# Broadcast of attention logits and reciprocals through a DRAM scratch in a four-layer graph kernel

**Profile.** One profiled execution on the slowest core, in us unless ns is written; L12 is line 12 of the kernel. 1 busy time (PEld: TensorE's weight loads), 2 busy tenths in 40 slices (PEclk: granted clock), 3 DMA queues, 4 the chain that ended last, 5 costly groups with the idle time before them and its releaser, 6 DMA issues.

```text
span 2600.1 us, 64265 instructions
## 1 busy us (share of the span) xinstructions
PE 2509.9 (97%) x21569; PEld 2313.4 (89%) x21569; DVE 2204.7 (85%) x8352; ACT 2107.7 (81%) x5836; POOL 1307.7 (50%) x2279
## 2 busy tenths in 40 slices
PE   4899999999999999999999999999999999999985
PEld 3789999999999999999999999999999999999864
DVE  5588888888888888888888888888888888988874
ACT  3788888888888888888888888888888888888853
POOL 4545555555455455455455455555545545545431
PEclk9999999999999999999999999999999999999987
DMA  4000000000000000000000000000000000000000
GB/s 135 1 2 16 12 18 18 10 18 18 10 18 18 10 18 18 10 18 18 9 18 18 14 14 18 17 11 18 18 10 18 18 10 18 18 9 14 9 9 13
DMA packets 41287, 44.29 MB, mean 17 GB/s; under 512 B 2816, under 2 KB 40448, under 8 KB 40832
## 3 DMA queue, kind: packets, MB, share of 16 engines
q1 hardware_dynamic: 40816, 39.14, 4.7%
q10 hardware_dynamic: 144, 1.05, 0.1%
HBM read 23.40 MB, written 16.78 MB: 15 GB/s over the span
## 4 chain that ended last, share of the span: by engine, by line
PE 92%; ACT 2%; DVE 2%; issue 2%; POOL 1%; SPq 1%; DMA 0%; DVEq 0%; ACTq 0%; POOLq 0%
PE pA L1119 15%; PE pB L1226 14%; PE pB L1119 10%; PE pB L1193 9%; PE pE L1119 7%; PE pC L1119 7%; PE pF L1347 4%; PE pF L1119 3%; PE pF L1360 2%; PE pA L1334 2%; PE pE L1110 2%; PE pE L1425 2%; PE pC L1269 2%; PE pA L1186 2%; PE pE L1410 1%
## 5 line engine op out<-in xcount | busy, mean ns | idle before, releaser
L707 ACT ACTIVATE F_s_t<-F_s_t,F_m 128x128 f32<-128x128 f32 x1024 | 318.9, 396 | 0.0
L496 POOL TENSOR_TENSOR C_hid_low<-C_hid_t,C_hid_high 128x512 fp32r<-128x512 f32 x64 | 83.5, 1304 | 452.9 <-ACT C_hid_high L573 452.9
L1226 PE MATMUL pB<-wout_high,B_h_high 128*128 128x258 f32 x1024 | 307.5, 300 | 1.7 <-DVE B_h_low L926 1.0
L1226 PE MATMUL pB<-wout_low,B_h_high 128*128 128x258 f32 x1024 | 290.5, 284 | 0.0
L1226 PE MATMUL pB<-wout_high,B_h_low 128*128 128x258 f32 x1024 | 289.2, 282 | 0.0
L1193 PE MATMUL pB<-probs,whs 128*128 128x128 f32 x2048 | 279.6, 280 | 1.9 <-ACT wh L647 1.1
L1193 PEld LDWEIGHTS pB<-probs,whs 128*128 128x128 f32 x2048 | 251.0, 193 | 3.5 <-issue 3.0
L1119 PE MATMUL pA<-wh_high,A_hT_high 128*128 128x512 f32 x512 | 224.2, 438 | 5.1 <-POOL wh_low L398 5.1
L490 POOL TENSOR_TENSOR B_h_low<-B_e,B_h_high 128x512 fp32r<-128x512 f32 x128 | 164.3, 1284 | 89.0 <-ACT B_h_high L640 89.0
L1226 PEld LDWEIGHTS pB<-wout_high,B_h_high 128*128 128x128 f32 x1024 | 193.8, 189 | 10.3 <-DVE B_h_low L926 1.6
L1119 PE MATMUL pA<-wh_low,A_hT_high 128*128 128x512 f32 x512 | 202.8, 396 | 0.0
(11 more groups left out here) (269 smaller groups left out, 9789.2 us busy)
## 6 DMA issues: line engine op xcount, KB each, us to landing
xs<-in_x SPq DMA_DIRECT2D x64, 256.0 KB, 2.7
out_x<-xs SPq DMA_DIRECT2D x64, 256.0 KB, 2.1
probs<-in_a_heads ACTq DMA_DIRECT2D x1, 1024.0 KB, 5.4
F_pT<-in_w_heads SPq DMA_DIRECT2D x2, 512.0 KB, 7.2
xs<-in_w_out SPq DMA_DIRECT2D x1, 1024.0 KB, 9.8
F_s_t<-in_wijT SPq DMA_DIRECT2D x1, 512.0 KB, 5.8
C_h_t<-in_a_out SPq DMA_DIRECT2D x1, 256.0 KB, 10.0
D_q_t<-in_w SPq DMA_DIRECT2D x1, 256.0 KB, 7.0
```

Of the source, the lines that this page charges most:

```text
L707: last = act.activation(F_s_t[:, s, h, :], F_s_t[:, s, h, :], ACT.Exp, scale=-1.0, bias=F_m[:, s, h:h + 1])
L1226: last = pe.matmul(pB[:, 0, 0:D + 2], a, w[:, k, :], start=(k == 0 and i == 0), stop=(k == KH - 1 and i == 2))
```

**Starting point.**

| what | before |
|---|---|
| time, median of three | 2607.76 us |
| span of the profiled execution | 2600.1 us |
| granted TensorE clock, mean | 0.989 |
| TensorE (PE) busy | 2509.9 us, 97%, 21569 matmuls |
| VectorE (DVE) busy | 2204.7 us, 85%, 8352 |
| ScalarE (ACT) busy | 2107.7 us, 81%, 5836 |
| GpSimd (POOL) busy | 1307.7 us, 50%, 2279 |
| DMA | 44.29 MB, mean 17 GB/s |
| chain of waits that ended last | PE 92%, ACT 2%, DVE 2%, issue 2% |

**Task.**

```python
def _gat_heads(x, adj, W, a):            # first layer: 4 heads, then 1 head
    Wh = jnp.einsum('bnf,hfo->bhno', x, W)
    f1 = jnp.einsum('bhno,ho->bhn', Wh, a[:, :O])      # own logit
    f2 = jnp.einsum('bhno,ho->bhn', Wh, a[:, O:])      # neighbour's logit
    e = f1[:, :, :, None] + f2[:, :, None, :]
    e = jnp.where(e > 0, e, LEAKY_ALPHA * e)
    e = jnp.where(adj[None, None] > 0, e, NEG_INF)
    attn = jax.nn.softmax(e, axis=-1)
    return jnp.einsum('bhnm,bhmo->bhno', attn, Wh)
...
# second layer: eight heads, softmax(q k^T), the sum divides the head's output
# fourth layer: one head, e = att_self + swapaxes(att_neigh, 1, 2), as above
x = x + _L0_gnn_ref(relu(ln(x))); x = x + _L1_gnn_ref(relu(ln(x)))
x = x + _L2_gnn_ref(relu(ln(x))); x = x + _L3_gnn_ref(relu(ln(x)))
```

**Change tried.** The neighbours' logits are written to a DRAM scratch and read back as a line that every partition gets. In A the eight logit columns are put in front of the 1,024 projection columns, and the 1,032 columns are projected in three parts of 344; GpSimd adds each node's own logit to the line. In C and E the leaky ReLU takes the line and the own logit as its bias. In F the reciprocals take the same way. All five lists of steps are new, SyncE gets one of its own, and the projections of A have three slots (of one graph each) instead of two.

```diff
+        FC = 2 * H0
+        THIRD = (FC + HD) // 3
-        whs = sb("whs", [P, G, H0, D])
+        SLOTS = 3
+        whs = sb("whs", [P, SLOTS, FC + HD])
+        A_line = nc.dram_tensor("A_line", [GRAPHS, P * H0], F32, kind="Internal").ap()
...
+            def A_store(g, p, s):
+                done(sp, "A_whc_f", g)
+                sp.dma_start(A_line[g].rearrange("(m h) -> m h", h=H0), whs[:, g % SLOTS, H0:FC]).then_inc(S[f"A_store{s}"], 16)
+            def A_row(g, p, s):
+                sp.wait_ge(S[f"A_store{s}"], 16 * (p + 1))
+                before(sp, "A_e", g - G + 1)
+                sp.dma_start(A_row_t[:, s, :], wide(A_line[g])).then_inc(S[f"A_row{s}"], 16)
+            def C_store(p):
+                both(sp, "B_whc", p)
+                    sp.dma_start(C_line[p].rearrange("(g m) -> m g", g=G), wh2[:, :, D + 1]).then_inc(S["C_store"], 16)
+            def C_row(p):
+                sp.wait_ge(S["C_store"], 16 * (p + 1))
+                before(sp, "C_leaky", p)
+                sp.dma_start(C_row_t[:, :], wide(C_line[p])).then_inc(S["C_row"], 16)
...
+            def F_row(p):
+                sp.wait_ge(S["F_store"], 16 * (p + 1))
+                before(sp, "F_on", p)
+                sp.dma_start(F_rT_t[:, :], F_line[p].unsqueeze(1).to_broadcast([HPC, DH, P * G * K])).then_inc(S["F_row"], 16)
...
-            def split_in_three(chain, f, f3, rest):
...
-            def F_fcopy(p):
...
-            def A_fleft(p):
...
-            def A_fright(p):
...
+            def A_e(g, p, s):
+                pool.wait_ge(S[f"A_row{s}"], 16 * (p + 1))
+                before(pool, "A_pT", g - G + 1)
+                row = A_row_t[:, s, :].rearrange("p (m h) -> p h m", h=H0)
+                own = whs[:, g % SLOTS, 0:H0].unsqueeze(2).to_broadcast([P, H0, P])
+                pool.tensor_tensor(A_l[:, s, :, :], row, own, ALU.add).then_inc(S["A_e"], 1)
...
-            def A_fround(p):
...
-                act.activation(pA[:, s, :], pA[:, s, :], ACT.Prelu, alpha=SLOPE_L0).then_inc(S["A_leaky"], 1)
+                act.activation(e, e, ACT.Prelu, alpha=SLOPE_L0).then_inc(S["A_leaky"], 1)
...
-                        last = act.activation(one, one, ACT.Prelu, bias=own[:, s, :], alpha=slope)
+                        last = act.activation(t[:, s, :], row[:, s * P:(s + 1) * P], ACT.Prelu, bias=own[:, s, :], alpha=slope)
...
-            def A_frest(p):
...
-            def F_fTc(p):
...
-            def F_rTc(p):
...
-                dve.tensor_tensor(pF[:, 0, :], pF[:, 0, :], F_rT_t[:, :], ALU.mult).then_inc(S["F_on"], 1)
+                dve.tensor_tensor(o, o, F_rT_t[:, :].rearrange("p (n g c) -> p c g n", g=G, c=K), ALU.mult).then_inc(S["F_on"], 1)
...
-            def A_f(p):
...
-            def A_wh_hi(g, p, s):
...
-            def A_wh_lo(g, p, s):
...
-            def A_s(g, p, s):
...
+            def A_wh(part):
+                def step(g, p, s):
+                    cols, bank = third(part, s)
+                    done(pe, "A_low", p)
...
+                    split_project(bank, A_hT, s, [w[:, :, cols] for w in wh_hl]).then_inc(S["A_wh_" + part], 1)
...
-            def C_fT(p):
...
-            def C_s(p):
...
-            def F_fT(p):
...
-            def F_rT(p):
...
-            def E_fT(p):
...
-            def E_s(p):
...
+SP_ORDER = """
+A_store.1:1 x_load:8 C_row:3 x_store:7 A_row.0:1 A_row.1:1 F_store:5 F_row:5 E_store:6 E_row:6 A_store.0:0 C_store:2
+""".split()
```

More of the change, by code:

```diff
@@ L40 @@
[L40 to L44, removed]
@@ L82, in gnn_stack @@
     F3 = w_l3.shape[1]
-    QUAD = 32
+    FC = 2 * H0
+    THIRD = (FC + HD) // 3
+    assert 3 * THIRD == FC + HD and THIRD > FC + D
     SCALE = float(DH) ** -0.5
@@ L96, in gnn_stack @@
         ident = sb("ident", [P, P])
[L97 to L102, removed]
         adj_i = sb("adj_i", [P, P], I32)
@@ L180, in gnn_stack @@
         F_pT = sb("F_pT", [P, G, HEADS_L1, P])
-        F_m, F_sum, F_rec = (sb(n, [P, G, HEADS_L1]) for n in ("F_m", "F_sum", "F_rec"))
+        F_m = sb("F_m", [P, G, HEADS_L1])
+        F_sum, F_rec = (sb(n, [P, HPC, G, K]) for n in ("F_sum", "F_rec"))
         wk_w, F_rT_t = sb("wk_w", [P, K, D]), sb("F_rT_t", [P, K * W])
-        F_f3, F_frest_t = sb("F_f3", [P, P], BF16), sb("F_frest_t", [P, G * HEADS_L1])
-        F_fT_t = sb("F_fT_t", [P, P], BF16)
         F_oT = high_low("F_oT", [P, K * W])
@@ L294, in gnn_stack @@
         LOADED = 16 * len(loads)
-        ZEROED = 15
-        BUILT = ZEROED + 11
+        ZEROED = 3
+        BUILT = ZEROED + 1
         WA_DOTS, WOUT_DOTS, W3_DOTS = 2 * K * H0, 2 * KH, 2 * K
-        ADJ_READY = 8 + 2 * (P // QUAD)
-        RSTD_OPS, FCOPY_OPS, RT_OPS = 2, 4, 2
+        ADJ_READY = 5
+        RSTD_OPS = 2
         BIASES = WA_DOTS + WOUT_DOTS + W3_DOTS
@@ L310, in wh_part, with third @@
         def wh_part(t, c):
-            return t[:, c, :, :].rearrange("p h d -> p (h d)")
+            if t is wh_w:
+                return t[:, c, :, :].rearrange("p h d -> p (h d)")
+            return t[:, c, FC:FC + HD]
+        THIRDS = {"f": (slice(0, THIRD), 0, 0), "m": (slice(THIRD, 2 * THIRD), 1, 0), "l": (slice(2 * THIRD, 3 * THIRD), 1, 1)}
+        def third(part, s):
+            cols = THIRDS[part][0]
+            return cols, pA[:, THIRDS[part][1 + s], 0:THIRD]
         def flat(t):
@@ L341, in _ @@
                 sp.dma_start(dst, src).then_inc(weights_loaded, 16)
-            for p in range(2, PAIR_SLOTS):
-                if p == STAGED.start:
-                    sp.wait_ge(wout_lows, 2)
+            for p in range(2, STAGED.start):
                 sp.wait_ge(x_loaded, 16 * p)
                 load(p)
[L347 to L351, removed]
@@ L352, in _, with staged_loads, x_load @@
-            for p in range(PAIRS - PAIR_SLOTS, PAIRS):
-                sp.wait_ge(stored, 16 * p)
-                store(p)
+            def staged_loads():
+                sp.wait_ge(wout_lows, 2)
+                for p in range(STAGED.start, PAIR_SLOTS):
+                    sp.wait_ge(x_loaded, 16 * p)
+                    load(p)
+            def x_load(p):
+                if p + PAIR_SLOTS < PAIRS:
+                    sp.wait_ge(stored, 16 * (p + 1))
+                    sp.wait_ge(x_loaded, 16 * (p + PAIR_SLOTS))
+                    load(p + PAIR_SLOTS)
@@ new lines, in C_store, with E_store @@
+            def C_store(p):
+                both(sp, "B_whc", p)
+                with nc.allow_non_contiguous_dma(reason="one logit of every node"):
+                    sp.dma_start(C_line[p].rearrange("(g m) -> m g", g=G), wh2[:, :, D + 1]).then_inc(S["C_store"], 16)
[3 more added lines that the diff above has]
+                sp.dma_start(C_row_t[:, :], wide(C_line[p])).then_inc(S["C_row"], 16)
+            def E_store(p):
+                done(sp, "E_hc", p)
+                with nc.allow_non_contiguous_dma(reason="one logit of every node"):
+                    sp.dma_start(E_line[p].rearrange("(g m) -> m g", g=G), E_h_t[:, :, F3 + 1]).then_inc(S["E_store"], 16)
@@ new lines, in E_row, with F_store @@
+            def E_row(p):
+                sp.wait_ge(S["E_store"], 16 * (p + 1))
+                before(sp, "E_leaky", p)
+                sp.dma_start(E_row_t[:, :], wide(E_line[p])).then_inc(S["E_row"], 16)
+            def F_store(p):
+                done(sp, "F_recip", p)
+                sp.dma_start(F_line[p].rearrange("j (n q) -> n j q", q=G * K), F_rec[:, :, :, :].rearrange("p j g c -> p j (g c)"))\
+                    .then_inc(S["F_store"], 16)
+            def F_row(p):
+                sp.wait_ge(S["F_store"], 16 * (p + 1))
+                before(sp, "F_on", p)
+                at_first(p, sp, other_lows, WIJ)
+                sp.dma_start(F_rT_t[:, :], F_line[p].unsqueeze(1).to_broadcast([HPC, DH, P * G * K]))\
+                    .then_inc(S["F_row"], 16)
@@ L355, in _ @@
+            rounds(sp, SP_ORDER, {
+                "x_store": store, "x_load": x_load, "A_store.0": A_store[0], "A_store.1": A_store[1],
+                "A_row.0": A_row[0], "A_row.1": A_row[1], "C_store": C_store, "C_row": C_row,
+                "E_store": E_store, "E_row": E_row, "F_store": F_store, "F_row": F_row,
+            }, {("A_store.0", 3): staged_loads})
             sp.wait_ge(stored, 16 * PAIRS)
@@ L373, in _ @@
                                pattern=[[-1, P]], channel_multiplier=1).then_inc(consts_built, 1)
[L374 to L392, removed]
             def wh_low():
@@ L426, in rstd @@
                 return step
-            def split_in_three(chain, f, f3, rest):
[L430 to L438, removed]
-                        both(pool, "B_whc", p)
-                    else:
-                        done(pool, "E_hc", p)
-                    pool.tensor_tensor(part(0), f, zero, ALU.add).then_inc(signal, 1)
-                    pool.wait_ge(signal, FCOPY_OPS * p + 1)
-                    pool.tensor_tensor(frest, f, part(0), ALU.subtract).then_inc(signal, 1)
```

(125 more changed lines are left out.)

202 lines of the change are left out of this document (63 added, 139 removed).

**Forecast.** TensorE was taken to bound the kernel: 1.86 us a pair saved, less 0.1 for switches, about 1.75 net, 112 us over 64 pairs. 2607.8 - 112 + 5 for waits gave about 2500 us, between 2470 and 2560.

**Effect.** Change in run time: +27.0%.

The changed kernel took 3311.97 us (median of 4 runs, 3301.06 to 3321.82) against 2608.55 us for the kernel before on the same chip: ratio 1.2702, 95% interval 1.2673 to 1.2731. The profiled execution took 3310.08 us, its span is 3308.3 us.

The account below looks back on a forecast made before the run.

Parts of the forecast that it names:

- TensorE as the limit: Whole kernel: TensorE, busy for all of 400 us at full clock, bounds it, so its work per pair counts.
- The step that failed: Filling and draining: DMA round trips replace serial chains of copies, transposes and products of about the same length.
- 5 us for all new waits: Whole kernel: the other engines keep up with a period some 4.5% shorter, with some waits, 5 us in all.
- the slower side that was named: A: one store and return open on TensorE each round, 5.4 us against 1.75 saved, 2840 us; chance of slower 0.15.
- The gain of 1.75 us a pair: TensorE: 1.86 us a pair of products and transposes goes, two more switches may cost 0.1; 112 us over 64 pairs.
- The size of the new products: Projection in A: 344 columns should cost 0.16 us, so 36 products replace 24 at 5.8 us for 5.8 us.
- Filling and draining: Start and end of the kernel: both stay alike, as the round trips match the replaced chains in length.
- instead of falling: VectorE (DVE), 88% busy before: it loses five small steps.

**Why the prediction was wrong.**

**The main cause.** Twice a round, for C and for E, the change stores 256 single logits of 4 bytes side by side in DRAM. Such a store took 8.35 us with nothing beside it, and 1.87 us when the same 256 pieces lay 64 bytes apart. Until it has landed, what is issued behind it on SyncE's queue comes late as well. With the stores spread and each line still waiting for its store (the lines then taken from a weight vector of the same size) the kernel took 2620.95 us instead of 3311.97.

**TensorE as the limit.** The prediction took TensorE to stay the limit. It did not: it idled 8.5 us of each 49.2 us round, which over 64 pairs is 544 us of the 703 us lost. About 5 us were before the transpose of E's probabilities and 3.3 us before the transposes of D. Its own work, which was to shrink, took 40.7 us a round. With the stores spread, and TensorE's list the same, it took 37.5 us (971.5 us busy in 1000, a round of 38.6 us). That is 3.2 us more a round, about 200 us over 64 pairs, and the trace shows one cause for it, the clock: after such waits the granted clock fell to 0.50, and 258-column products began 0.21 us apart instead of 0.12. From 1000 to 2000 us its mean was 0.91, with the stores spread 1.00. The Trainium skill, TensorE: Matmul & The Clock Gate, section Part 1: The HAM clock gate, says that the clock has two levels and that activity decides between them; the trace agrees, with 0.50 after idle time and 1.00 in steady work.

**The step that failed.** It read: the DMA round trips replace serial chains of copies, transposes and products of about the same length. So they had no price in the sum beyond 5 us for all new waits. Only the slower side that was named had one, 2.7 us for each transfer, taken from a 256 KB load of x. No row that it went by timed the chains or a small store. The chains of the kernel before, on ScalarE, from the copy of the logits to the leaky ReLU that uses them:

```profile
1396.59 0.39 ACT L729 ACTIVATE E_h_t<-pE 128x260 f32<-128x260 f32 x1
1403.84 0.39 ACT L647 ACTIVATE wh<-pB 128x258 f32<-128x258 f32 x1 [1.38 <-PE pB L1226]
1404.77 0.59 ACT L663 ACTIVATE pE<-pE,E_h_t 128x128 f32<-128x128 f32 x2
1407.86 0.59 ACT L663 ACTIVATE pC<-pC,wh 128x128 f32<-128x128 f32 x2
```

From the end of the copy they took 7.8 us for E (1396.98 to 1404.77) and 3.6 us for C. Between the same two steps the changed kernel took 13.2 us for E and 15.3 us for C, and in these the stores of only 1 KB took 9.7 and 9.1 us until the line could be fetched. With the stores spread it was still 7.3 us for E and 10.7 us for C. So the lengths were never alike for C, and for E only without the slow store. Bytes say nothing on such a store; the count and the place of its pieces do.

**Waiting for a store, or standing behind it.** With the lines of C and E read at once from a weight vector, without waiting for their stores, the kernel took 3076.88 us, and with all four lines read so 3073.73 us (one run each). So most of the loss stayed. In the second of these E's line was issued 0.4 us behind E's store, needed nothing of it, and was used only 10 us later, after ScalarE had waited for it. With the stores spread the same line landed 3.0 us after its issue (median). So the store also holds up the transfers behind it on its queue (no run issued them from another one): in the changed kernel the load of x, issued 4.3 us after C's store, was used 8.0 us after its issue. Moving that load ahead of E's store took away most of TensorE's wait for D (66.2 to 9.5 us in 1000 us), but 51.7 us came up before F's transposes and the time was 3355.26 us.

**The slower side that was named.** The prediction's way to lose was one store and return in A lying open on TensorE at 2.7 us a transfer, 2840 us in all. The kind of loss was right, the transfer and the size were not: with A and F freed from their stores too, only 3 us more were gained. A's pieces are 16 bytes; 256 such pieces took 1.65 to 2.05 us.

**The gain of 1.75 us a pair.** The size of the new products was right: 0.16 us for 344 columns. Even with the stores spread, though, the gain did not reach the end: 2620.95 us is 16 us above the kernel before in the same comparison (2604.43 us). A round still takes 38.6 us (41 rounds between stores of the output, from 615.6 to 2199.2 us; before, from 603.8 to 2188.1 us). TensorE, which was never idle in it before, is now busy for 1.1 us less, not 1.75, and idle for these 1.1 us. Filling and draining did not stay alike either: the first output leaves at 228.1 us instead of 217.5 us, and from the first output to the last it takes 2389.8 us instead of 2380.1 us, in rounds of the same length. With rounds of equal length, that is the whole of the 20.7 us between the spans of the two profiled executions. In 400 us VectorE rose from 353 to 367 us busy instead of falling. Groups of VectorE from 1000 to 2000 us, first the kernel before, then the one with the stores spread (count, busy us, mean ns):

```profile
L1030 DVE TENSOR_TENSOR pF<-pF,F_rT_t 128x512 f32<-128x512 f32 x26 | 18.2, 700 | 3.1 <-DVE F_rT_t L1024 0.5
...
L857 DVE TENSOR_SCALAR D_z_t<-xs,D_mv,D_rs 128x256 f32<-128x256 f32 x52 | 24.1, 463 | 0.0
...
L947 DVE TENSOR_SCALAR C_e<-C_e 128x512 f32<-128x512 f32 x26 | 10.2, 392 | 0.0
```

```profile
L832 DVE TENSOR_SCALAR D_z_t<-xs,D_mv,D_rs 128x256 f32<-128x256 f32 x51 | 49.8, 1016 | 0.0
...
L908 DVE TENSOR_SCALAR C_e<-C_e 128x512 f32<-128x512 f32 x26 | 28.6, 1102 | 3.8 <-ACT C_e L655 2.0
...
L981 DVE TENSOR_TENSOR pF<-pF,F_rT_t 128x512 f32<-128x512 f32 x26 | 28.4, 1092 | 0.8 <-DMA F_rT_t<-F_line 0.8
```

The last of these, which multiplies by the reciprocals, took 700 ns before, when it read them in order and not every fourth element; the order was not tried by itself. The other two are unchanged in the program and took two to three times as long; they stood beside GpSimd (next section but one). That this VectorE time is what ate the gain was not tried by a run of its own; it is argued from these rows and from TensorE's largest remaining wait, 15.3 us in 1000, which is for the first of them.

**What to carry to other kernels.**

Price a small store by its pieces and where they land, not by its bytes: side-by-side pieces of a few bytes made a 1 KB store take 8.35 us. Put the values of one partition together into wider pieces before they go out (8-byte pairs alone brought 3312 us down to 2664 us), and look at what is issued behind such a store on the same queue, even where it depends on nothing. Before calling two chains equally long, time both in a trace: here 7.8 and 3.6 us stood against 13.2 and 15.3 us. When a change takes work from the busiest engine, check first that no other engine's waits become the round.

**What the runs showed of the hardware.**

The time of 256 stored pieces followed how closely they lie in DRAM. With 16 in 64 bytes they took 8.35 to 8.76 us, with 8 they took 3.78 to 4.16, with 4 they took 1.65 to 2.05, and with 1 they took 1.56 to 1.87, so about half a microsecond more for each piece above four. Whether 64 bytes is the unit that counts stays open, as no other distance was tried. The Trainium skill, DMA: Bandwidth & Descriptors, section Specifications, says that a transfer below 512 bytes makes the DMA read, modify and write. No run here shows that mechanism, and size alone does not give the time: 4-byte pieces took 8.35 us or 1.87 us by their spacing. The time is not in the DMA engines' packets: of the 8.45 us of such a store they moved nothing in the last 6.4 us. Nor did they in the last 6.9 us before ScalarE got a line that had been issued behind one. What comes late is the signal of landing, of the store and of what stands behind it. Where the writes wait for each other stays open.

VectorE's TENSOR_SCALAR lasted until the GpSimd step that was already running had ended. Timeline of both in the run with the stores spread:

```profile
1501.67 1.33 POOL L514 TENSOR_TENSOR xs<-xs,bl_b 128x512 f32<-128x512 f32 x1
1501.78 1.36 DVE L832 TENSOR_SCALAR D_z_t<-xs,D_mv,D_rs 128x256 f32<-128x256 f32 x1
```

The step began 0.11 us after GpSimd's and ended 0.14 us after it; the shortest in this run took 0.396 us. The Trainium skill, SBUF — State Buffer, section Who interferes with whom, says that `tensor_scalar` can take a port pair that VectorE shares with GpSimd, and that the one that issues second is blocked for the whole of the other's instruction; the trace agrees, with 1.36 us against 0.396. It can also be GpSimd's step that grows. In the kernel before, the step on `C_e` began 0.17 us behind a GpSimd step and kept its 0.39 us, and that GpSimd step took 0.83 us, where the median was 0.56; an earlier VectorE step was still running when it began.
